# A second PSUM bank for the last experts' outputs, and one early weight load cut in two

## The edit

In the last layer's turn of the last sample, the odd experts write their outputs to the first bank of psS instead of psY, and an expert from the second on waits for the addition of the expert two before it (expert 1, which has none, for the last projection of the attention). The load of the first layer's experts 2 and 3 (counted from 0) becomes two loads with a semaphore each; the two parts have 512 KB each. In the scheduler the dependences follow, and both parts have the arrival time that the whole had.

```diff
-MOE0_FROM = (0, 1, 2, 4, 6, E8)
+MOE0_FROM = (0, 1, 2, 3, 4, 6, E8)
...
-    ... ("moe0_2", 16.8), ("moe0_3", 19.8), ("moe0_4", 23.0), ...
+    ... ("moe0_2", 16.8), ("moe0_3", 16.8), ("moe0_4", 19.8), ("moe0_5", 23.0), ...
...
-                out[e] = add("tensor", "out", *a, e, k, cost=0.223, rank=4, after=[gelu[e], first_acc.get(e - 1), chain["y"] if e == 0 else None])
+                out[e] = add("tensor", "out", *a, e, k, cost=0.223, rank=4, after=[gelu[e], first_acc.get(e - 2 if i == 3 and g == G - 1 and e > 1 else e - 1) if e != 1 or i < 3 or g < G - 1 else None, chain["y"] if e == 0 else None])
...
+        def ps_out(i, g, e):
+            return psS[:, 0, 0:P] if last_turn(i, g) and e % 2 else ps_y
...
+        def last_turn(i, g):
+            return i == 3 and g == G - 1
...
-                dve.scalar_tensor_tensor(acc_of(i, g), ps_y, comb[g][:, e:e + 1], xa[g][:, :] if i == 0 and e == 0 else acc_of(i, g),
+                dve.scalar_tensor_tensor(acc_of(i, g), ps_out(i, g, e), comb[g][:, e:e + 1], xa[g][:, :] if i == 0 and e == 0 else acc_of(i, g),
...
-                    if n:
-                        pe.wait_ge(s["y_added"], n)
+                    if last_turn(i, g) and e == 1:
+                        pe.wait_ge(s["project_done"], HEAD_LAYERS * G)
+                    elif n:
+                        pe.wait_ge(s["y_added"], n - 1 if last_turn(i, g) and e else n)
...
-                last = mm(ps_y, hT[e % 2][:, k * P:(k + 1) * P], w2_chunk(i, e, k), start=k == 0, stop=k == HC - 1)
+                last = mm(ps_out(i, g, e), hT[e % 2][:, k * P:(k + 1) * P], w2_chunk(i, e, k), start=k == 0, stop=k == HC - 1)
```

More of the change, by code:

```diff
@@ L84, in steps @@
     for name, at in (("start", 0.9), ("x", 3.75), ("ctx", 4.5), ("wa", 4.9), ("places", 4.8), ("wc", 6.0), ("lens", 4.8), ("heads0", 9.3), ("moe0_0", 11.0), ("small", 11.8), ("moe0_1", 13.2),
-                     ("keyrows", 14.0), ("b2", 14.2), ("moe0_2", 16.8), ("moe0_3", 19.8), ("moe0_4", 23.0), ("wq0", 25.2), ("heads1", 26.7), ("heads2", 28.7), ("gated", 36.3),
+                     ("keyrows", 14.0), ("b2", 14.2), ("moe0_2", 16.8), ("moe0_3", 16.8), ("moe0_4", 19.8), ("moe0_5", 23.0), ("wq0", 25.2), ("heads1", 26.7), ("heads2", 28.7), ("gated", 36.3),
                      ("wq1", 36.5), ("wq2", 39.2), ("moeB", 51.0)):
@@ L605, in build @@
         names = """x_in ctx_in wa_in places_in  lens_in keyrows_in heads_in0 heads_in1 heads_in2 wq_in0 wq_in1 wq_in2 wo_in0 wo_in1 wo_in2 small_in b2_in gated_in
-            moe0_in0 moe0_in1 moe0_in2 moe0_in3 moe0_in4 moeB_in moe3_in out_done
+            moe0_in0 moe0_in1 moe0_in2 moe0_in3 moe0_in4 moe0_in5 moeB_in moe3_in out_done
             half_ready vaug_zeroed zeroed b2_zeroed comb_zeroed ones_ready vec_step tau_step blocks_ready k_bias_ready q_bias_ready
```

## The program it belongs to

```python
# mixing: windowed attention over ctx (block 0), 16-head attention (blocks 1 to 3)
x = x + L0_xcond(ctx, layernorm(x), lens, pt, W_a, W_c)
x = x + L0_ffn(layernorm(x))   # 8 experts, gelu, hidden 512, top 2, layernorm at its end
...
x = x + L1_ffn(layernorm(x))   # 16 gated experts and a shared one
...
x = x + L2_ffn(layernorm(x))   # 8 experts, relu, hidden 512, top 2
...
def L3_ffn(x, router_w, w1, w2):          # the last step of all
    top_w, top_i = top_k(softmax(x @ router_w.T), 2)
    comb = sum over k of (top_w / sum(top_w))[k] * one_hot(top_i[k], 8)
    h = gelu(einsum('nc,ech->enh', x, w1))   # every expert, for every token
    y = einsum('enh,ehc->enc', h, w2)
    return einsum('ne,enc->nc', comb, y)
```

## The kernel as it stood

| what | before |
|---|---|
| median of 3 runs | 174.71 us (173.82 to 175.27) |
| profiled execution | 173.8 us |
| span of its slowest core (2) | 172.0 us |
| spans of the 8 cores | 170.0 to 172.0 us |
| TensorE matmul busy | 160.5 us (93%) |
| VectorE / ScalarE / GpSimd busy | 85.1 / 91.9 / 41.7 us |
| chain that ended last | PE 70%, DVE 8%, DMA 6% |
| granted TensorE clock | 0.996 to 1.000 on all cores |

### Profiler output for the unedited kernel

How to read it: one execution, slowest core, us unless ns; L and a number is a source line. 1 busy time by engine, 2 the same in 40 slices (tenths; PEclk the granted TensorE clock), 3 DMA queues, 4 the chain that set the end, 5 groups by cost and what they waited for, 6 DMA issues and landing times.

```text
span 172.0 us, 4870 instructions; the slowest of 8 cores (170.0 to 172.0 us)
## 1 busy us (share of the span) xinstructions
PE 160.5 (93%) x1852; PEld 149.3 (87%) x1852; DVE 85.1 (49%) x272; ACT 91.9 (53%) x245; POOL 41.7 (24%) x124
## 2 busy tenths in 40 slices
PE   7988699999999788989999999999999999999993
PEld 7867599999989767778889999999988899999992
DVE  2983122547336986578765626334543462442111
ACT  2666576564898351324756454665656427724240
POOL 8224733540004730214066000330001500022000
PEclk9999999999999999999999999999999999999999
DMA  5899999799910998000000000000000000000000
GB/s 138 213 263 341 323 307 366 264 322 312 328 72 0 358 293 330 6 4 0 4 0 0 4 4 0 0 2 4 4 0 6 0 0 4 0 4 15 0 4 15
DMA packets 3942, 18.52 MB, mean 108 GB/s; under 512 B 704, under 2 KB 2128, under 8 KB 3152
## 3 DMA queue, kind: packets, MB, share of 16 engines
q1 hardware_dynamic: 3632, 17.97, 32.1%
q10 hardware_dynamic: 288, 0.25, 0.5%
HBM read 18.09 MB, written 0.13 MB: 106 GB/s over the span
## 4 chain that ended last, share of the span: by engine, by line
PE 70%; DVE 8%; DMA 6%; issue 5%; SPq 5%; ACT 4%; POOL 1%; ACTq 0%; DVEq 0%; POOLq 0%
PE psY L1230 27%; PE psH L1230 24%; PE psS L1230 16%; DMA moeA<-in_moe 6%; SPq L678 3%; PE psM L1230 1%; DVE m_pad L1110 1%; ACT hT L965 1%; DVE gated_h L1203 1%; DVE gated_h L1195 1%; ACT probs L914 1%; ACT L965 1%; PE psH L1462 1%; SPq L700 1%; ACT L914 1%
## 5 line engine op out<-in xcount | busy, mean ns | idle before, releaser
L965 ACT ACTIVATE hT<-psH,small 128x128 f32<-128x128 f32 x128 | 36.4, 370 | 26.0 <-PE psH L1230 20.1
L1230 PE MATMUL psY<-moeA,hT 128*128 128x128 f32 x256 | 36.0, 280 | 1.2 <-ACT hT L965 0.6
L1230 PE MATMUL psH<-xnT,moeA 128*128 128x128 f32 x256 | 34.2, 277 | 1.9 <-DMA moeA<-in_moe 1.5
L1230 PEld LDWEIGHTS psY<-moeA,hT 128*128 128x128 f32 x256 | 31.4, 191 | 3.0 <-ACT hT L965 1.1
L1230 PEld LDWEIGHTS psH<-xnT,moeA 128*128 128x128 f32 x256 | 31.3, 192 | 2.3 <-DMA moeA<-in_moe 1.8
L1172 DVE SCALAR_TENSOR_TENSOR x<-psY,comb,x 128x128 f32<-128x128 f32 x32 | 11.2, 349 | 26.8 <-PE psY L1230 24.2
L763 POOL TENSOR_TENSOR rstd_experts<-mv_experts,half 128x1 f32<-128x1 f32 x8 | 4.5, 558 | 65.2 <-DVE mv_experts L1014 65.2
L961 ACT ACTIVATE hT<-psH 128x512 f32<-128x512 f32 x16 | 9.6, 597 | 16.8 <-PE psH L1230 14.9
L1230 PE MATMUL psY<-moeB,hT 128*128 128x128 f32 x128 | 18.2, 280 | 0.0
L1230 PE MATMUL psH<-xnT,moeB 128*128 128x128 f32 x128 | 17.5, 277 | 0.0
L1230 PEld LDWEIGHTS psY<-moeB,hT 128*128 128x128 f32 x128 | 15.9, 191 | 0.6 <-ACT hT L965 0.2
(11 more groups left out here) (172 smaller groups left out, 229.0 us busy)
## 6 DMA issues: line engine op xcount, KB each, us to landing
moeB<-in_moe SPq DMA_DIRECT2D x1, 4096.0 KB, 17.9
moeA<-in_moe SPq DMA_DIRECT2D x1, 4096.0 KB, 17.0
moeA<-in_moe SPq DMA_DIRECT2D x3, 1024.0 KB, 12.2
gated_w<-in_gated SPq DMA_DIRECT2D x1, 1920.0 KB, 19.9
heads<-in_heads SPq DMA_DIRECT2D x3, 516.0 KB, 13.9
moeA<-in_moe SPq DMA_DIRECT2D x2, 512.0 KB, 10.6
heads<-in_heads SPq DMA_DIRECT2D x3, 256.0 KB, 15.4
first<-in_first SPq DMA_DIRECT2D x1, 192.0 KB, 4.0
```

What stands on the lines that cost most here:

```text
L965: last = act.activation(dst[:, cols], bank[:, cols], ACT.Relu if i == 2 else ACT.Gelu, bias=b1)
L1230: return pe.matmul(o, l, r, start=start, stop=stop)
```

## A guess before measuring

TensorE, busy for 93% of the span, was taken as the bound. Removing 0.59 us of waiting at the end plus 0.0 to 0.2 us at the start took 0.7 us off 174.71, giving 174.0 us, range 173.2 to 174.8.

## Timing with the edit

Run time stayed within half a per cent, down by 0.43%.

The kernel takes 173.71 us after the change and 174.31 us before, medians of 22 runs each. The ratio is 0.9957, with a 95% interval of 0.9939 to 0.9975: 0.75 us less, between 0.44 and 1.06. A few runs of either kernel, up to 197 us, had cores at a lower granted clock and are left out of the ratio.

What follows compares the result with a forecast made beforehand.

Steps and rivals of the forecast that it cites:

- forecast gain of 0.7 us: Whole kernel: 0.59 us at the end plus 0.0 to 0.2 us in the first layer, off 174.71 us.
- forecast time of 174.0 us: Whole kernel: 174.71 us less 0.7 us, range 173.2 to 174.8; within 1% of before given 0.94.
- The mechanism at the end: Last turn's end: expert six's addition holds back the last eight matmuls; with a second bank they follow directly.
- The size of the gain at the end: Last eight matmuls: the wait for the addition goes, so the end moves forward about 0.59 us on every core.
- The gain from the cut load: First layer: expert two starts near 17.6 instead of 19.16, waits return later; about 0.2 us survives on the slowest core.
- 0.4 us of waiting in front of expert three: First layer, slowest core: expert three's half still lands at 19.1, so 0.4 us of waiting returns.
- at that place: First layer, wait for experts two and three's load: other cores waited 0 to 0.6 us and keep at most that.
- 1.6 us sooner: First layer's cut load: at about 325 GB/s, half of the megabyte lands about 1.6 us earlier.
- The feared loss: First layer: smaller pieces slow a full queue, expert four's load lands 0.8 us later, cancelling the end's gain: 174.8 us.

## Looking back

### Why the prediction was right, and which term was mis-sized

**The measured outcome and its cause.** The change took 0.75 us off (ratio 0.9957, interval 0.9939 to 0.9975). The cause is the second bank, and of it the bank for the very last expert: with the second bank alone the kernel took 173.20 us beside 173.72 us of the kernel before (ratio 0.9955), with the bank for only the last expert 173.16 us (0.9962), and with the cut load alone 173.55 us (0.9994, interval 0.9974 to 1.0015).

**The forecast gain of 0.7 us held, and the forecast time of 174.0 us with it.** The time was taken from a median of three runs, 174.71 us, where 22 runs give 174.31, so it came out 0.29 us above the measured 173.71. The mechanism at the end held too: TensorE is busy almost throughout, the last expert's output waited for the addition of expert six, and a second bank lets it follow at once.

**The size of the gain at the end was the mis-sized term.** The prediction took it to be 0.59 us, the idle time that the profile gives for the matmuls, in the sum "0.59 plus 0.0 to 0.2". In the traces the last two groups of matmuls started 1.65 us apart before and 0.89 us apart after, and the last two additions 1.72 and 0.95 us apart: the place became shorter by 0.76 to 0.77 us. With the second bank alone the mean span of the cores fell by 0.77 us. The missing 0.17 us is an overlap in the trace: a group of eight is shown as 1.06 us long, but the next group starts 0.89 us after it where nothing waits. Idle time is counted from the shown end, so it leaves the overlap of two groups out, which a wait takes away as well. The row of the weight loads came closer, with an idle time of 0.75 us before the same group; its groups overlap too (0.97 us long, 0.89 us apart where nothing waits), by 0.08 us. The Trainium skill, page "Perfetto Trace Analysis", section "Tensor Engine Instruction (MATMUL, LD_WEIGHTS)", says that the end of a TensorE instruction in a trace is estimated and not observed. The trace fits that in so far as the shown end of one group (1.06 us) lies 0.17 us behind the start of the next (0.89 us); matmuls that truly overlap would look the same, and no run here tells the two apart.

**The gain from the cut load was expected to be 0 to 0.2 us, and was about nothing.** The prediction had expert two start sooner and its wait come back ahead of experts three and four. On the core that had waited 1.53 us in front of expert two this was seen: expert two started at 16.89 instead of 19.16 (not all of it by the cut: in that execution the core reached its first expert 0.59 us sooner and issued the load 1.7 us sooner), and expert four at 22.09 instead of 22.17, after a new wait of 1.59 us. The prediction also put 0.4 us of waiting in front of expert three; the twelve matmuls that contain it lasted 1.88 us on that core and 1.50 us where no load is awaited, so about 0.38 us stood there. Over all cores the picture is less clean. The prediction said that the other cores waited "at that place", ahead of expert two; in the execution that it read, only one of them did (0.52 us), and two waited ahead of expert four already (0.18 and 0.64 us), which this cut could not shorten. And half of the load did not land 1.6 us sooner, as reckoned from 325 GB/s, but about 0.8 us (16.6 against 17.5 us, means of 16 and 24 cores).

**That the gain of 0.7 us came so near the measured 0.75 is in part luck.** Two errors, 0.17 us too little at the end and up to 0.2 us too much at the start, cancel.

**The feared loss came in the load but not in the time.** The prediction's way to 174.8 us was that smaller pieces slow the full queue, so that expert four's load lands 0.8 us later. It did land later: at 21.6 and 21.7 us, means over eight cores, in the two kernels with the cut load, against 20.9 to 21.2 in three without it, about 0.6 us. Its issue was later too by about 0.8 us (9.6 against 8.8), with one more load ahead of it, so that the smaller pieces slow the queue is not shown. TensorE waited ahead of expert four on 11 of 16 cores with the cut and on 8 of 24 without. Yet with the cut load alone the kernel took 173.55 us beside 173.72 (ratio 0.9994, at most 0.26 us slower by its interval), and the mean span of its cores was 0.04 us less. Why the later landing cost nothing that shows over the runs stays open.

**What the whole of that early wait is worth was not in the prediction.** In a kernel whose first layer never waits for the later weights, because experts two to seven use those of experts zero and one, the mean span of the cores fell by 0.36 us, but the time only by 0.10 us (ratio 0.9994, interval 0.9972 to 1.0015), where 0.3 to 0.8 us had been expected. The interval does not exclude that the time fell by as much as the mean span. If it did fall by less, the likely reason is that the time is that of the slowest of eight cores. A core that comes late to its first expert, by nearly 2 us (15.92 against 14.08 us), has its weights waiting when it arrives and can still end last. In the kernel with the bank for only the last expert, both such cores took 153.3 us from that product to the last addition. In eight of the twelve runs without the waits, one core still had a span of 172.0 us or more; that it was a late one is not shown, since only one of these runs was profiled, and none of its cores was late.

### What to carry to other kernels

Read what a wait of TensorE costs from the starts of the groups on either side, set against the distance of two groups that follow without a wait, and not from the idle time in front of the group, which came out 0.17 us short here. Read it on every core, and in more than one profiled execution, before building on where it stands: here the same kernel's cores waited ahead of different experts. A second bank in a chain of output, addition, output pays where nothing else is left for TensorE to do, which in this kernel was once, at the very end. Cutting a load in a queue that is already full brought its first half about 0.8 us sooner here, its second half 0.7 us later and the next load 0.6 us later, and gained nothing that could be measured; look at the next two loads and their users before counting on it. And where the time is that of the slowest of several cores, ask whether the cores that are late for another reason have the wait at all; if not, taking it away may bring less than its mean, which these runs suggest but do not show.

### What was not expected of the hardware

The same loads land at different times on different cores, and not in the order of their issue. In the profiled execution before, the load of experts two and three was issued between 7.1 and 9.3 us and landed between 16.4 and 19.1: on core 7 it was issued at 8.3 and landed first, at 16.4, on core 4 it was issued at 7.1 and landed at 16.9. The wait for the first layer's weights was 1.5 us on core 2 and nothing on cores 1, 4, 5 and 7; after the change, cores 0, 2, 6 and 7 waited. From the start of the experts to the last addition the rest is very steady: in the kernel whose experts two to seven use the first two experts' weights, so that none waits for a later load, it was 154.07 to 154.12 us on all eight cores, 154.08 on core 0 and 154.12 on core 1. The lines are the first and the last of these cores' timelines, core 0 and then core 1:

```profile
14.36 2.03 PE L1232 MATMUL psH<-xnT,moeA 128*128 128x128 f32 x16
...
168.44 0.35 DVE L1174 SCALAR_TENSOR_TENSOR x<-psY,comb,x 128x128 f32<-128x128 f32 x1 [1.37 <-PE psY L1232]
```

```profile
13.75 2.03 PE L1232 MATMUL psH<-xnT,moeA 128*128 128x128 f32 x16
...
167.87 0.35 DVE L1174 SCALAR_TENSOR_TENSOR x<-psY,comb,x 128x128 f32<-128x128 f32 x1 [1.37 <-PE psY L1232]
```

So in that execution nearly all of the scatter between the cores was there before the experts began, at 13.8 to 14.4 us; where cores do wait for the experts' weights, the rest of it is added by about 23 us. Not all of it is the loads': in the kernel with the bank for only the last expert one core reached its first expert only at 15.92 us, after TensorE had waited 2.18 us for VectorE and then run at a granted clock of 0.79, 0.50 (its level of 1.2 GHz) and 0.86 in the three stretches of 2 us from 10 to 16 us.
